# Clipping limits of a state update: computed in mid-tile from PSUM instead of between tiles from SBUF

### What does this kernel compute?

```python
xc = silu(conv(x @ W_in_left.T + t_emb) + b_conv)          # DI = 1024
xn = layernorm(xc) * ln_g + ln_b
Bm, Cm, dt = split(xn @ W_xproj.T, 3)                       # 16 each
dt = tanh(dt @ W_dt.T + b_dt) * 0.01
Ad = 1.0 + dt * (-tanh(A_log))
Bd = Bm * minimum(norm(xn), 1.0)
def step(h, inputs):                                        # h: (batch, 16, 1024)
    ad, bd, xt, ct = inputs
    h = clip(h * ad[:, :, None] + bd[:, :, None] * xt[:, None, :], -10.0, 10.0)
    return h, einsum('bd,bdh->bh', ct, h)
out = x + (y + D * xn) * silu(gate) @ W_out.T
```

### Which lines change?

The reciprocal is written into PSUM, in 16 columns behind those that hold the decays, and copied from there to `ip` in SBUF by a further instruction, so `coef_step` counts 9 a tile instead of 8. `limits` reads the PSUM copy instead of `ip` and is called behind `output_coefs` in pair 5, ahead of `input_coefs`, and no longer behind pair 7. In tile 0 its place stays.

```diff
@@ decays
                 dve.wait_ge(coef_step, n0 + 5)
-                nc.vector.reciprocal(ip[:], pp[p][:].rearrange("p g t -> p (g t)")).then_inc(coef_step, 1)
+                nc.vector.reciprocal(grown_steps(U), pp[p][:].rearrange("p g t -> p (g t)")).then_inc(coef_step, 1)
+                dve.wait_ge(coef_step, n0 + 6)
+                nc.vector.tensor_copy(ip[:], grown_steps(U)).then_inc(coef_step, 1)
+
+            def grown_steps(U):
+
+                ps = first_small if U == 0 else wb[bank_use("sm", U)[0]]
+                return ps[:, 3 * P + ITEMS:3 * P + 2 * ITEMS]
@@ input_coefs
-                dve.wait_ge(coef_step, n0 + 6)
+                dve.wait_ge(coef_step, n0 + 7)
@@ limits
-                if U == 0:
-                    dve.wait_ge(coef_step, 6)
+                dve.wait_ge(coef_step, STEPS * U + 6)
                 p = U % 2
-                nc.vector.tensor_scalar(lim[p][:, 0, :], ip[:], CLIP, None, ALU.mult)
-                nc.vector.tensor_scalar(lim[p][:, 1, :], ip[:], -CLIP, None, ALU.mult).then_inc(coef_done, 1)
+                nc.vector.tensor_scalar(lim[p][:, 0, :], grown_steps(U), CLIP, None, ALU.mult)
+                nc.vector.tensor_scalar(lim[p][:, 1, :], grown_steps(U), -CLIP, None, ALU.mult).then_inc(coef_done, 1)
@@ the loops over tiles (all three alike)
                     if m == 5:
                         output_coefs(U)
+                        limits(U)
                         input_coefs(U)
                     if m == 6:
                         low_coefs(U)
-                    if m == 7:
-                        limits(U)
@@
-STEPS = 8
+STEPS = 9
```

More of the change, by code:

```diff
@@ L1685, in _ @@
                     output_coefs(1)
+                    limits(1)
                     input_coefs(1)
@@ L1688, in _ @@
                     low_coefs(1)
-                if m == 7:
-                    limits(1)
             for T in range(1, QUIET):
@@ L1733, in _ @@
                         low_coefs(U)
-                    if m == 7 and prepare:
-                        limits(U)
             V = TILES - 1
```

### What does the profiler show before the change?

The page is one execution under the profiler, slowest core; times in us unless marked ns, Lnnn a source line. Parts: engine busy times, 40 slices in busy tenths (PEclk is TensorE's granted clock), DMA queues, the critical chain, the costliest instruction groups (busy, mean ns, idle before and its releaser), DMA issues.

```text
span 609.6 us, 11108 instructions; the slowest of 8 cores (603.7 to 609.6 us)
## 1 busy us (share of the span) xinstructions
PE 574.1 (94%) x3672; PEld 358.4 (59%) x3672; DVE 480.9 (79%) x740; ACT 353.1 (58%) x853; POOL 426.2 (70%) x385
## 2 busy tenths in 40 slices
PE   5976799999999999999999999999999999999996
PEld 5863457566665756666565656656575665454545
DVE  3788697887869787887978788787878688989874
ACT  0465758475784858567493758658494757252301
POOL 2728497968787798858778597867879596646200
PEclk9988999999999999999999999999999999999999
DMA  7912321151322617244341725345251522122201
GB/s 210 313 54 77 120 97 44 69 191 53 134 73 91 205 69 251 98 140 171 115 151 69 221 96 136 147 138 168 73 198 68 159 75 99 51 78 80 76 13 52
DMA packets 38457, 71.98 MB, mean 118 GB/s; under 512 B 10096, under 2 KB 12016, under 8 KB 38400
## 3 DMA queue, kind: packets, MB, share of 16 engines
q1 hardware_dynamic: 38400, 71.28, 35.5%
HBM read 37.68 MB, written 8.39 MB: 76 GB/s over the span
## 4 chain that ended last, share of the span: by engine, by line
PE 67%; DVE 10%; issue 8%; ACT 6%; POOL 6%; DMA 1%; DVEq 0%; SPq 0%; ACTq 0%; POOLq 0%
PE py L675 16%; PE wb L715 12%; PE wb L616 8%; PE px L660 8%; DVE st L1504 6%; PE wb L542 6%; PE wb L545 5%; POOL dx L1256 4%; ACT cf L1033 2%; PE py L689 2%; ACT xn L947 2%; PE wb L589 1%; PE wb L645 1%; DMA win<-in_w_in 1%; PE px L572 1%
## 5 line engine op out<-in xcount | busy, mean ns | idle before, releaser
L1504 DVE CUSTOM_DVE_ANT_0 st<-px,st,lim 128x1024 f32<-128x1024 f32 x254 | 329.5, 1338 | 63.4 <-PE px L660 61.3
L675 PE MATMUL py<-st,lhc 128*32 128x512 f32 x1024 | 124.8, 605 | 3.4 <-issue 2.7
L1182 POOL TENSOR_TENSOR tap<-tap,later 128x512 f32<-128x512 f32 x78 | 94.2, 1207 | 4.1
L660 PE MATMUL px<-stack,cf 32*128 32x512 f32 x512 | 80.1, 495 | 11.7 <-DVE st L1504 9.8
L660 PEld LDWEIGHTS px<-stack,cf 32*128 32x128 f32 x512 | 32.5, 181 | 58.8 <-issue 30.4
L909 ACT ACTIVATE later<-wb,early_consts 128x256 f32<-128x256 f32 x156 | 64.2, 506 | 0.0
L1033 ACT ACTIVATE cf<-wb 64x512 fp32r<-64x512 f32 x64 | 38.0, 593 | 44.5 <-PE wb L645 43.4
L675 PEld LDWEIGHTS py<-st,lhc 128*32 128x32 f32 x1024 | 27.2, 110 | 58.6 <-issue 57.6
L616 PE MATMUL wb<-wg_hi,xg_hi 128*128 128x512 f32 x128 | 55.8, 436 | 1.6 <-ACT xn L988 1.5
L542 PE MATMUL wb<-chunk_high,ring 128*128 128x256 f32 x256 | 51.3, 289 | 0.0
L616 PE MATMUL wb<-wg_hi,xg_lo 128*128 128x512 f32 x128 | 50.6, 395 | 0.0
(11 more groups left out here) (187 smaller groups left out, 1144.8 us busy)
## 6 DMA issues: line engine op xcount, KB each, us to landing
stack<-xhi SPq DMA_DIRECT2D x256, 64.0 KB, 1.9
ring<-win_parts SPq DMA_DIRECT2D x32, 512.0 KB, 5.5
stack<-xn SPq DMA_DIRECT2D x224, 32.0 KB, 1.8
res<-in_xtok SPq DMA_DIRECT2D x16, 256.0 KB, 3.0
out<-res SPq DMA_DIRECT2D x15, 256.0 KB, 5.3
xt<-in_xT SPq DMA_DIRECT2D x7, 512.0 KB, 4.0
sg<-in_xgate SPq DMA_DIRECT2D x13, 256.0 KB, 3.8
st<-in_w_gate SPq DMA_DIRECT2D x4, 512.0 KB, 13.9
```

The costliest lines, as they stand in the source:

```text
L660: mm = nc.tensor.matmul(px[g][:, h * HALF:(h + 1) * HALF], cf[rows, u, s, :], stack[rows, u, s, :], start=True, stop=True, tile_position=( ...
L675: mm = nc.tensor.matmul(py[sg_ * QROWS:(sg_ + 1) * QROWS, h * HALF:(h + 1) * HALF], lhc[T % 2][:, sg_, u, :], state(u, s, g)[:, h * HALF:( ...
L1182: nc.gpsimd.tensor_tensor(acc, acc, later[q % 2][tap - 1][:, :, :, 0:n].rearrange("p k n x -> p (k n) x"), ALU.add)\
L1504: nc.vector._custom_dve(ADD_SAT, out=state(u, s, g), in0=px[g][:], in1=before, s0=lim[T % 2][:, 0, col:col + 1], s1=lim[T % 2][:, 1, col:c ...
```

### How fast was the old version?

| | before |
|---|---|
| time, median of 2 runs | 611.12 us (611.1 to 611.13) |
| the profiled execution's own time | 611.56 us |
| its span on the slowest core (all: 603.7 to 609.6) | 609.6 us |
| TensorE matmul (PE) busy | 574.1 us, 94% |
| VectorE (DVE) busy | 480.9 us, 79% |
| GpSimd (POOL) busy | 426.2 us, 70% |
| ScalarE (ACT) busy | 353.1 us, 58% |
| chain that ended last, by engine | PE 67%, DVE 10%, issue 8%, ACT 6%, POOL 6% |

### What was expected?

TensorE, busy 94%, was taken to set the pace inside a tile, with waits crossing to VectorE. 611.1 - 2.5 (hold-ups) + 2.2 (copy) + 0.3 (limits) = 611.1, less 0.8 for the slowest core: 610.3 us, range 607.3 to 612.6.

### What happened to the run time?

Run time stayed within half a per cent, up by 0.38%.

The changed kernel takes 614.1 us (median of 11 runs) where the kernel before takes 611.77 us (median of 10). The ratio of the undisturbed runs is 1.0038, with a 95% interval of 1.0028 to 1.0048: slower by 2.3 us, not faster by 0.8.

What follows compares the result with a forecast made beforehand.

Steps and rivals of the forecast that it cites:

- the starting point: Whole kernel before the change: the time the forecast's terms were added to, 611.1 us.
- What held the limits back: Between two tiles: SBUF-to-SBUF limit instructions wait for a running GpSimd instruction; reading PSUM loses the whole 6.2 us excess.
- What the hold-ups cost: Between two tiles: only excess above 0.63 us of idle time counts, 1.5 + 0.85 + about 0.1, 2.5 us in all.
- The copy in the chain: Sums, scan, reciprocal to next update: the added copy costs some 0.25 us in about nine tiles, 2.2 us.
- The limits in mid-tile: Middle of the tile: limits delay the input coefficients by 0.33 to 0.45 us, with slack in most tiles; 0.3 us counted.
- The 0.8 us taken off for the slowest core: Whole kernel: the slowest core has the large hold-ups, others may hold them elsewhere, so 0.8 us less.
- The rival that the prediction named: Delay of 0.25 + 0.33 us reaches TensorE in 15 tiles, 8.7 us, nothing back: 619.8 us; slower by over 2%: 0.02.

Runs made afterwards that it cites:

- the last and fastest: Changed kernel with the copy put behind the updates of pair 5 and the limits in pair 6, read from PSUM: ratio 0.9999 to the kernel before, 611.64 us.

### Why was the prediction wrong?

The prediction said 610.3 us with a range of 607.3 to 612.6; measured were 614.1 us, slower by 2.3 us (ratio 1.0038, 1.0028 to 1.0048). Of the 3.8 us between the two, 0.65 us is the starting point: the prediction counted from 611.1 us, two runs, and ten runs gave 611.77. The kernel is slower because the reciprocal's detour through PSUM and the limits were put into two stretches where VectorE has no idle time and TensorE waits for it: they add 3.6 us to the tiles, and the hold-ups that went away with the change were worth only about 1.8 us. Step by step:

1. **What held the limits back: right.** A VectorE instruction that reads SBUF and writes SBUF was taken to wait for a running GpSimd instruction. In the trace of before, all 61 limit instructions that took over 0.3 us, on all eight cores, end 0.03 to 0.04 us after a GpSimd instruction ended, and in the changed kernel, with the input in PSUM, each took 0.16 to 0.17 us. By the Trainium skill, SBUF — State Buffer, Who interferes with whom, a `tensor_scalar` in a two-port mode and a GpSimd instruction exclude each other for a whole instruction, and a VectorE instruction with at most one SBUF input outside these modes doesn't contend. The traces agree: from SBUF the instruction is held to 0.03 to 0.04 us behind the end of GpSimd's, from PSUM it takes 0.16 to 0.17 us. With the limits moved to the middle of the tile but still read from SBUF they were held again (7.9 us of excess on a mean core, against 6.1 us before), and the kernel took 622.2 us (ratio 1.0156). So the old place alone was not the cause. No kernel read them from PSUM at the old place; read from PSUM they were free at both of the other places that were run.

2. **What the hold-ups cost: over-sized.** Of 6.2 us of excess the prediction counted 2.5 us on the path, what exceeded the idle time behind it at each boundary, on one core of one execution. They were worth about 1.8 us. That is what is left when the added 3.6 us of points 3 and 4 are set against the growth of the stretch from the first update of tile 0 to that of tile 15, 1.75 us (519.26 to 521.00 us, medians of the cores); with tile 0 left out, whose length varies most, the growth is 2.1 us and they were worth 1.5 us. The trace also shows where the rest went. The intervals between the last update of a tile and the first of the next shrank by 2.1 us in all, 1.65 us of it at the end of tile 6, although the limits' new place adds 0.16 us to six of them; the insides of the tiles grew by 3.8 us, of which copy and limits explain only 2.6 us. A late start of a tile was partly made up inside it, and that went too: tile 7, behind the longest hold-up, went from 34.31 to 35.21 us, 0.90 us more, of which copy and limits explain 0.45 us, and its interval ahead of pair 2 is 0.44 to 0.45 us longer in the changed kernel and in each of the five others run, in all of which the hold-up in front of it shrank or went.

3. **The copy in the chain: right in size.** The copy from PSUM to SBUF was taken to lengthen the chain sums, scan, reciprocal, next update by 0.25 us in nine tiles, 2.2 us. It is 0.29 us in the six odd tiles up to 11 and 0.27 us in tiles 13 and 14, 2.3 us. With the copy alone added to the kernel before, tile 11 grew from 34.75 to 35.05 us and the kernel took 1.0022 times as long (1.0009 to 1.0035). The copy itself takes 0.17 us; it costs 0.29 us since the update used to start 0.21 us behind the start of the reciprocal and now follows a pair of instructions of which the second waits for the first. With the copy put behind the updates of the pair it cost a step of 0.08 us in the six odd tiles (in tiles 13 and 14 that place brought nothing), and the ratio fell to 1.0007 (0.9995 to 1.0019).

4. **The limits in mid-tile: the step that failed.** The prediction took the cost of the two limit instructions at their new place to be a delay of the input coefficients, said that these have slack in most tiles and counted 0.3 us. It looked at who reads the coefficients and not at what stands next on VectorE: the update of pair 6, for which there is no idle time in the odd tiles nor in 13 and 14. The two steps of 0.08 us delay it, and TensorE's inputs for pair 7 behind it, by 0.16 us in eight tiles, 1.3 us. With the limits moved on by one pair, to a place where VectorE waits some 0.25 us for TensorE anyway, the interval shrank by 0.16 us in exactly these eight tiles, and the ratio fell from 1.0038 to 1.0022 (1.0011 to 1.0034, which overlaps 1.0028 to 1.0048 a little, so that the whole time alone would be weak evidence).

5. **The 0.8 us taken off for the slowest core: unfounded.** The prediction supposed that the slowest core is slow by its hold-ups. But a hold-up of 2.25 to 2.27 us stood at the end of tile 6 on seven of the eight cores, and the core without it had a span of 603.7 us, the others 605.5 to 609.6 us: the others differ among each other by more than it does from the next. After the change, with no hold-up on any core, the spans still reach from 607.4 to 612.2 us.

Copy, limits and hold-ups sum to + 2.3 + 1.3 - 1.8 = + 1.8 us. That is the growth of the traced stretch, from which the 1.8 us were taken, so the sum is no check of its own. The whole kernel grew by 2.3 us (1.7 to 2.9 us, 0.28% to 0.48% of 611.8). The remaining 0.5 us can't be settled from one trace on each side; in the trace of after the two longest cores (spans 611.7 and 612.2 us) took 16.3 us from the last update to the end, at a lower granted clock, where no core of before took more than 14.8 us, and the longest core without that had a span of 611.1 us. The check on the whole is the kernel with both the copy and the limits at places with less cost, and the limits read from PSUM: it took 0.9999 (0.9985 to 1.0012) of the time before, which excludes 1.0038, though the idea and the number of instructions are the same and only the places differ. The rival that the prediction named, 0.58 us of added delay in each of 15 tiles and nothing back (619.8 us), was wrong too: the even tiles up to 12 have time to spare at these places, and tile 12 takes 34.18 and 34.17 us.

What remains open is the gain of a kernel that loses the hold-ups and adds nothing. The kernel with both moved to the better places was 0.28 us shorter than before from the first update of tile 0 to that of tile 15, with 0.08 us added in six tiles and 0.26 us in two, so the gain is 1.3 us by it and 1.8 us by the changed kernel (0.9 and 1.5 us with tile 0 left out); these are estimates from one trace of each kernel, and that kernel has 0.3 us more in tile 8 for which no cause is known. No kernel without the copy gave a time. Leaving the copy out and reading the reciprocal from PSUM is not possible as it stands, since the input coefficients are a `tensor_tensor` product whose other factor lies in PSUM, and of its two inputs only one can come from there.

### What carries over to other kernels?

An instruction is moved into idle time only if the idle time is on its own engine, just ahead of the next instruction for which another engine waits. So look at what the engine does next at the new place, in each kind of tile, and not at who uses the result: here the two limit instructions, where they weren't held, were free behind the last update of a tile (0.63 us of idle time followed) and cost 0.16 us a tile two pairs earlier. A short instruction costs more in a chain that waits for it (0.29 us) than beside the chain (a step of 0.08 us), as the next one can no longer start under the tail of the one before.

A hold-up between VectorE and GpSimd depends on alignment to tenths of a microsecond. It is to be counted over all cores, and what it costs is to be taken from the length of this tile and the next together.

### What else the runs showed

A second instruction of the same kind mostly slips in behind a held one, but not always. With the limits in mid-tile and read from SBUF, the first limit instruction was held in 80 places, and behind it the second took 0.16 us in 67 of them and 1.22 to 1.24 us in 13. Hundredths of a microsecond don't tell the cases apart: with the second starting at 402.67 us and the next GpSimd instruction at 402.68 us it was held for 1.22 us, while in the kernel with the copy alone a second one at 297.15 us, with GpSimd's next at 297.17 us, took 0.16 us.

In the last output projection some cores show a granted clock below full speed: 0.72 in a stretch of 6 us, part of it at 1.2 instead of 2.4 GHz. Core 5 after the change, and core 6 of the same execution (span of the stretch, PE busy, PEld, DVE, ACT, POOL, PEclk, DMA share, GB/s):

```profile
600.00:606.00 6.00, 5.15 (x30) 4.82 (x29) 2.09 (x4) 1.20 (x2) 0.00 (x0) 0.72 0.14 44
```

```profile
600.00:606.00 6.00, 4.54 (x36) 4.10 (x37) 3.38 (x6) 1.19 (x2) 0.00 (x0) 1.00 0.29 87
```

TensorE had idled 0.78 and 0.67 us just ahead of it, for VectorE, on both. On core 5 the clock fell, and the matmuls of 128x256 took 0.41 us for a while (602.1 to 605.3 us) instead of 0.28; on core 6 it stayed at full speed with the same idle times. From the last update to the end such a core took 16.3 us instead of 14.6 to 14.8. It was seen on two of the eight cores after the change and on none of before, but also on two to four cores in four of the experiments (16.2 to 16.3 us) and on none in the last and fastest; whether the change has a part in it, one trace on each side can't tell. With the limits in mid-tile and read from SBUF the same came in the middle of the kernel: on the slowest core the clock fell four times, each time after TensorE had idled about 0.9 and 0.75 us for an update, and the matmuls of 128x512 took 0.63 us for a while instead of 0.40.
